# Loads of expert vectors spread over attention's units, attention's loops written out, per-tile waits, and early query rows

## The diff under test

- In layer 0's attention, the loops over batch rows are written out on SyncE, TensorE and ScalarE, so that `b` is a constant.
- SyncE issues the vector loads (`vec0`, `b3`) in parts of three or four granules after each of the 12 units' own loads, and no longer between the last shift stores.
- At the end of layer 0, VectorE waits for a tile's own semaphore `rows_loaded[t]`; the count `rows_picked`, which SyncE raised after issuing all loads, is gone.
- The first two query rows of layer 1's attention are loaded in the routing stage ahead of it, before the `u2` weights; `q_row` and its semaphores live longer for that.

```diff
--- before.py
+++ after.py
@@ -898,11 +898,16 @@
 
                 first_loads(sp, (2, 3))
                 store_shift(0, 0)
-                with sp.Fori(0, BATCH - 1) as b:
+                turns = (BATCH - 1) * GROUPS
+                for b in range(BATCH - 1):
                     for g in range(GROUPS):
                         store_shift(*after(b, g, 1))
                         sp.wait_ge(pv_done, b * (GROUPS * NS) + (g + 1) * NS + 2)
                         load(sp, b + 1, g)
+                        n = b * GROUPS + g
+                        load_vectors(sp, range(NGRAN * n // turns, NGRAN * (n + 1) // turns), vec0, 0, PER0, b3, f0_b3,
+                                     vecs_in0)
+
                 def first_steps(sp):
                     sp.wait_ge(scattered, 16 * 2 * NBLK)
                     experts = {}
@@ -914,11 +919,8 @@
                     for e in range(N_EXP):
                         sp.dma_start(w3[:, e], f0_w3[e].rearrange("(f p) g -> p f g", p=P)).then_inc(w3_in, 16)
 
-                store_shift(BATCH - 1, 1)
-                load_vectors(sp, range(NGRAN // 2), vec0, 0, PER0, b3, f0_b3, vecs_in0)
-                store_shift(BATCH - 1, 2)
-                load_vectors(sp, range(NGRAN // 2, NGRAN), vec0, 0, PER0, b3, f0_b3, vecs_in0)
-                store_shift(BATCH - 1, 3)
+                for g in range(1, GROUPS):
+                    store_shift(BATCH - 1, g)
                 first_steps(sp)
                 sp.wait_ge(shift_in, 32 * NU)
 
@@ -1061,7 +1063,7 @@
                 loaded(0, 1)
                 first_pass(uses, 0, 1, 0, HALFC)
                 unit(0, 0, has_last=False)
-                with pe.Fori(0, BATCH - 1) as b:
+                for b in range(BATCH - 1):
                     for g in range(GROUPS):
                         unit(*after(b, g, 1))
                 for g in range(1, GROUPS):
@@ -1097,7 +1099,7 @@
                 act.sem_inc(exp_done, 2)
                 act.sem_inc(o_out, 1)
                 unit(0, 0, has_last=False)
-                with act.Fori(0, BATCH - 1) as b:
+                for b in range(BATCH - 1):
                     for g in range(GROUPS):
                         unit(*after(b, g, 1))
                 for g in range(1, GROUPS):
@@ -1540,11 +1542,11 @@
             rstd = sb("rstd1", [P, 2, 2, QT], F32, c)
             eps_twice = sb("eps_twice", [P, 1], F32, c)
             rows_loaded = [sem(f"rows_loaded{i}_d", c) for i in range(NTILE)]
-            (wvo_ready, wvo_out, rows_picked, eps_set, att_turned, att_out, wo_ready, x1_out, sum_steps, norm_steps,
+            (wvo_ready, wvo_out, eps_set, att_turned, att_out, wo_ready, x1_out, sum_steps, norm_steps,
              moments_ready, dev_ready, xn_ready, xn_turned, xn_out, xm_ready, xm_turned, xm_out, g_ready, g_out,
              q_ready, k_ready, v_ready, q_out, k_out, v_out, x_added) = (
                 sem(f"{n}_d", c) for n in (
-                    "wvo_ready", "wvo_out", "rows_picked", "eps_set", "att_turned", "att_out", "wo_ready", "x1_out",
+                    "wvo_ready", "wvo_out", "eps_set", "att_turned", "att_out", "wo_ready", "x1_out",
                     "sum_steps", "norm_steps", "moments_ready", "dev_ready", "xn_ready", "xn_turned", "xn_out",
                     "xm_ready", "xm_turned", "xm_out", "g_ready", "g_out", "q_ready", "k_ready", "v_ready", "q_out",
                     "k_out", "v_out", "x_added"))
@@ -1561,9 +1563,6 @@
                 results_sent(sp, sends0)
                 for t in range(NTILE):
                     load_rows(sp, 0, picked, t, rows_loaded)
-                for t in range(NTILE):
-                    sp.wait_ge(rows_loaded[t], 32)
-                    sp.sem_inc(rows_picked, 1)
 
             @block.gpsimd
             def _(pool):
@@ -1709,7 +1708,7 @@
                                                 X[:, blocks_of(t), :], ALU.add))
                     sums.settle()
                     dve.sem_inc(x1_out, 1)
-                    dve.wait_ge(rows_picked, t + 1)
+                    dve.wait_ge(rows_loaded[t], 32)
                     for k in range(2):
                         for j in range(QT):
                             n = t * QT + j
@@ -1761,19 +1760,28 @@
             for e in range(N_EXP):
                 sp.dma_start(u2[:, e], f1_w2[e].rearrange("(f p) g -> p f g", p=P)).then_inc(u2_in, 16)
 
-        route(1, 2, *squarings(4, SQUARINGS + NROT - 1), sync=load_u2)
+        q_row = sb("q_row", [P, 2, T], F32, between)
+        q_in = [sem(f"q_in{i}") for i in range(2)]
+
+        def load_queries(sp, b):
+            sp.dma_start(q_row[:, b % 2], q_all[:, b * T:(b + 1) * T]).then_inc(q_in[b % 2], 16)
+
+        def load_early(sp):
+            for b in range(2):
+                load_queries(sp, b)
+            load_u2(sp)
+
+        route(1, 2, *squarings(4, SQUARINGS + NROT - 1), sync=load_early)
 
 
 
         with phase() as c:
-            q_row = sb("q_row", [P, 2, T], F32, c)
             p_sb = sb("p_sb", [P, 2, T], F32, c)
             p_t = sb("p_t", [P, 2, BLK, P], F32, c)
             top = sb("top", [P, BLK], F32, c)
             bias = sb("bias", [P, BLK], F32, c)
             den = sb("den", [P, BLK], F32, c)
             rden = sb("rden", [P, BLK], F32, c)
-            q_in = [sem(f"q_in{i}", c) for i in range(2)]
             (t_ready, t_out, dve_steps, s_ready, bias_ready, p_ready, y_ready, y_out, scattered, named) = (
                 sem(f"{n}_a", c) for n in ("t_ready", "t_out", "dve_steps", "s_ready", "bias_ready", "p_ready",
                                            "y_ready", "y_out", "scattered", "named"))
@@ -1797,9 +1805,6 @@
             @block.sync
             def _(sp):
                 assert BATCH == 4
-
-                def load(b, slot):
-                    sp.dma_start(q_row[:, slot], q_all[:, b * T:(b + 1) * T]).then_inc(q_in[slot], 16)
 
                 def vectors(grans):
                     load_vectors(sp, grans, vec1, FIRST1, PER1, b2, f1_b2, vecs_in1)
@@ -1812,12 +1817,10 @@
                         load_step_rows(sp, 1, s, xs1, rows_in1)
                         load_weights(sp, s, experts, u1, 0, (f1_w1,), u1_in)
 
-                load(0, 0)
-                load(1, 1)
                 vectors(range(NGRAN // 3))
-                for slot in range(2):
-                    sp.wait_ge(s_ready, (slot + 1) * BLK)
-                    load(2 + slot, slot)
+                for b in range(2):
+                    sp.wait_ge(s_ready, (b + 1) * BLK)
+                    load_queries(sp, b + 2)
                 vectors(range(NGRAN // 3, NGRAN))
                 first_steps()
```

## What the kernel has to compute

```python
xn = _layernorm(x)
x = x + _L0_attn_ref(xn, ...) + _L0_ffn_ref(xn, ...)   # 16 heads of 8, causal; 8 experts, top 2
xn = _layernorm(x)
x = x + _L1_attn_ref(xn, ...) + _L1_ffn_ref(xn, ...)   # 1 head of 128, causal; 8 experts, top 2, plus the "abel" branch

# _L0_attn_ref, the part that matters here
dot = jnp.einsum('bqhd,bkhd->bhqk', q, k)              # b = 4, h = 16, t = 1024, d = 8
dot = jnp.where(causal[None, None], dot, -jnp.inf)
attn = jax.nn.softmax(dot, axis=-1)
out = jnp.einsum('bhqk,bkhd->bqhd', attn, v).reshape(b, t, h * d)
return out @ Wo

# _L0_ffn_ref, for each expert e
y = _expert_ffn(x, w1[e], b1[e], w2[e], b2[e], wg[e], bg[e], w3[e], b3[e])
out = out + we[..., None] * y
```

## The kernel as it stood

| what | value |
|---|---|
| time, median of 3 runs | 1255.63 us (1255.3 to 1256.35) |
| the profiled execution | 1259.47 us, span 1257.8 us |
| mean granted TensorE clock | 0.920 of full speed |
| busy share of the span | PE 83%, DVE 65%, ACT 54%, POOL 27% |
| vector loads in layer 0's attention | 38 issued from 540.73 to 577.3 us, 40 from 580.24 to 617.0 us, so 1.9 us for a granule's pair |
| SyncE in the unit before the loop's turn | its own loads issued until 289.18 us, its next shift store at 298.05 us |
| loads of picked rows | 16, median 5.2 us from issue to landing |
| last exponential of layer 0's attention | 643 to 645 us |

### Its profile

How to read it: one execution, slowest core, us unless ns; L and a number is a source line. 1 busy time by engine, 2 the same in 40 slices (tenths; PEclk the granted TensorE clock), 3 DMA queues, 4 the chain that set the end, 5 groups by cost and what they waited for, 6 DMA issues and landing times. The chain is left out here.

```text
span 1257.8 us, 27570 instructions
## 1 busy us (share of the span) xinstructions
PE 1045.7 (83%) x8696; PEld 684.8 (54%) x8696; DVE 813.2 (65%) x2404; ACT 683.8 (54%) x1180; POOL 336.0 (27%) x444
## 2 busy tenths in 40 slices
PE   4765899998999899997579999927868887999865
PEld 3544234443443334333248999925556667999722
DVE  3654989987889799986018888629844443333157
ACT  0551056665666566665368888614424447777421
POOL 3001227720000000000002555511127731666500
PEclk9977589998999899998689999968889998999989
DMA  3585453333223221311335666250043344444051
GB/s 94 189 274 152 113 180 101 100 86 89 50 53 101 54 59 47 105 29 36 89 108 162 203 201 195 76 136 2 1 119 98 95 97 128 153 149 153 29 150 50
DMA packets 155481, 135.39 MB, mean 108 GB/s; under 512 B 27156, under 2 KB 136061, under 8 KB 155355
## 3 DMA queue, kind: packets, MB, share of 16 engines
q1 hardware_dynamic: 142164, 103.89, 30.2%
q0 software_dynamic: 11680, 29.36, 7.0%
q10 hardware_dynamic: 1510, 0.49, 0.2%
HBM read 82.74 MB, written 47.94 MB: 104 GB/s over the span
## 5 line engine op out<-in xcount | busy, mean ns | idle before, releaser
L1089 ACT ACTIVATE probs<-ps 128x1024 f32<-128x1024 f32 (+3 forms) x384 | 290.8, 812 | 219.5 <-PE ps L998 167.7
L1116 DVE CUSTOM_DVE_ANT_0 masked<-ps,strip_q 128x384 bf16<-128x384 f32 (+3 forms) x512 | 233.2, 485 | 38.6 <-PE ps L961 34.6
L961 PE MATMUL ps<-ks,qs 48*128 48x512 bf16 (+3 forms) x768 | 232.3, 351 | 16.5 <-DVE maxima L1116 7.0
L1221 POOL DMA_INDIRECT y_rows<-y,places x156 | 156.3, 1002 | 138.4 <-DVE y L1253 93.5
L1119 DVE TENSOR_REDUCE maxima<-ps 128x1 f32<-128x512 f32 x256 | 176.3, 689 | 23.9 <-PE ps L961 21.4
L1014 PE MATMUL ps<-probs,vs 128*32 128x256 f32 (+3 forms) x2048 | 181.1, 429 | 0.2 <-ACT o_sb L1079 0.2
L988 PE MATMUL ps<-qs,ks 51*128 51x512 bf16 (+3 forms) x768 | 151.7, 341 | 33.0 <-DMA qs<-shift_t 21.1
L961 PEld LDWEIGHTS ps<-ks,qs 48*128 48x128 bf16 x768 | 64.2, 94 | 186.8 <-DVE maxima L1119 55.6
L665 POOL DMA_INDIRECT x_slots<-XN,slot_of x128 | 125.5, 981 | 60.1 <-issue 37.5
L653 POOL DMA_DIRECT2D x_slots<-blank x6 | 9.1, 1545 | 280.4 <-PE ps L1014 135.7
L988 PEld LDWEIGHTS ps<-qs,ks 51*128 51x128 bf16 x768 | 45.3, 94 | 58.5 <-DMA qs<-shift_t 21.8
(11 more groups left out here) (244 smaller groups left out, 1800.7 us busy)
## 6 DMA issues: line engine op xcount, KB each, us to landing
x_slots<-blank POOLq DMA_DIRECT2D x6, 1872.0 KB, 13.3
w<-in_L_ffn_w_dram SPq DMA_DIRECT2D x86, 128.0 KB, 3.5
wg<-in_L_ffn_wg_dram SPq DMA_DIRECT2D x39, 256.0 KB
picked<-in_L_ffn_w_dram SPq DMA_DIRECT2D x39, 256.0 KB
v_padded<-vpad SPq DMA_DIRECT2D x8, 1024.0 KB, 5.0
vs<-v_padded SPq DMA_DIRECT2D x16, 512.0 KB
picked<-y_rows SPq DMA_DIRECT2D x32, 256.0 KB, 5.2
qk_parts<-parts SPq DMA_DIRECT2D x48, 128.0 KB
```

The lines of the kernel that those rows point to most:

```text
L961: pe.matmul(ps[:, bank, 0:w], qs[g][rows, a, qb * P:(qb + 1) * P], ks[g][rows, a, kt * TILE:kt * TILE + w], start=True, stop=True).then_in ...
L1089: act.activation(probs[:, s % 2, 2 * pair:2 * pair + 2, 0:w], ps[:, 2 + 2 * (k % 2):4 + 2 * (k % 2), 0:w], ACT.Exp)\
L1116: dve.tensor_tensor_reduce(masked[:, BANKS.index(bank), 0:w], ps[:, bank, 0:w], strip_q[:, TILE - w:], 1.0, NEG, ALU.add, ALU.max, accum_o ...
L1221: pool.indirect_dma_start(y_rows[layer], bass.IndirectOffsetOnAxis(ap=places[:, s % PLACES, j:j + 1], axis=0), y[:, s % 2, j, :], None, bo ...
```

## A guess before measuring

The prediction saw TensorE waiting in three places while nothing it computes is missing. Gains of 10.0 + 21.0 + 6.6 + 2.9 = 40.5 us leave 1215 us; one given back makes 1216 us, range 1209 to 1227.

## On the chip

Run time went down by 3.1%.

The changed kernel takes 1215.82 us (median of 4; 1212.66 to 1221.2) against 1255.55 us for the kernel before on the same chip: 0.9687 of it, 95% interval 0.9651 to 0.9723. The profiled execution took 1214.54 us, with a span of 1212.8 us. The profiled execution of the kernel before took 1259.47 us, 3.9 us above its median, so the two traces differ by 44.9 us where the medians differ by 39.7 us.

The account below looks back on a forecast made before the run.

Parts of the forecast that it names:

- two turns of attention's loop: Layer 0's attention: TensorE's and ScalarE's jump back costs 5.0 us at each of two turns; writing out gives 10.0 us.
- the last shift stores: End of layer 0's attention: vector loads ahead in SyncE's queue delay the shift stores; moving them gives 7.0 + 14.0 = 21 us.
- picked rows: End of layer 0: VectorE can start near 835.0 instead of 841.69 us, not waiting for all 16 loads' issue: 6.6 us.
- query rows: Start of layer 1's attention: loading the first query rows earlier brings the first scores forward by about 2.9 us.
- 1 us given back: Layer 0's attention: 1 us of the gain returned for vector loads that collide with a shift store.
- Spread loads: Layer 0's attention units: three or four granules, 1.9 us each, fit SyncE's free 8.9 us or more and cost nothing.
- The strongest way to a slower kernel: Layer 0's attention: granule issue takes twice as long, shift stores late some 6 us in twelve units: about 1287 us; slower 0.02.

## Review

### Why the prediction was right, and where its terms were off

The prediction was 1216 us, from four terms: 10.0 us for two turns of attention's loop, 21 us for the last shift stores, 6.6 us for picked rows, 2.9 us for query rows, and 1 us given back. The kernel took 1215.82 us.

**Main cause: the last shift stores.** It was said that SyncE's vector loads hold back the shift stores that TensorE needs for the last two units of layer 0's attention. This was right and is the largest part of the gain. ScalarE idled 8.18 and 15.26 us at the starts of those units before and 0.85 and 0.65 us after. With the vector loads alone put back there, the kernel took 1242.49 us, 26.7 us above the changed kernel; ScalarE again idled 7.05 and 16.28 us, and the stretch from the shift store ahead of unit (3,1) to the next stage's end grew by 23.5 us. The term was 21 us, and the two traces, before and after, differ by 24.8 us from the first exponential of unit (3,1) to the first load of picked rows. The waits themselves were worth 21.9 us: the prediction took off 1.2 us for an undisturbed start, which is the idle time of a step inside a unit (1.19 us in the trace before), while the undisturbed starts of units there stand at 0.78 to 0.85 us. What the term left out is what comes after a wait: in the kernel before, the last unit, which starts after the 15.26 us of waiting, took 24.1 us (621.18 to 645.24) and after the change 21.9 us (592.79 to 614.68), with the granted clock at 0.50 to 0.88 in its first 12 us before and at 1.00 after.

**Spread loads cost nothing in the units.** It was said that three or four granules fit behind a unit's own loads. This was right. With the loops of TensorE and ScalarE kept and the loads spread, the twelve units from (0,1) to (3,0) took 354.4 us, against 354.5 us in the kernel before without these loads. The strongest way to a slower kernel, a shift store late in all twelve units, did not come about, and the 1 us given back for loads that collide with a shift store shows in no trace.

**The loop's turns: right cause, wrong size.** It was said that each of two turns costs 5.0 us, on TensorE and ScalarE, and that nothing changes within a unit. The turn is TensorE's alone: the shift stores stood 33.70 and 33.53 us apart across the turns before; with only ScalarE's loop kept, they stood 28.65 us apart there too, and with only TensorE's loop kept, 33.2 us. The table has the stretch from unit (0,1) to unit (3,1), twelve units, in each trace, with the falls of the granted clock that don't belong to a turn:

| TensorE's code | kernel | stretch, us | falls |
|---|---|---|---|
| loop | before | 354.5 | 0 |
| loop | changed, both loops kept | 354.4 | 0 |
| loop | changed, TensorE's loop kept | 355.7 | 0 |
| written out | changed, later execution | 345.5 | 0 |
| written out | changed, row and query waits restored | 345.6 | 0 |
| written out | changed | 348.8 | 1 |
| written out | changed, vector loads at the end | 348.9 | 1 |
| written out | changed, ScalarE's loop kept | 350.8 | 2 |

Without a fall, writing out gives 354.5 - 345.6 = 8.9 us: the turns cost 5.0 and 4.8 us, and twelve units at 28.77 us, where they took 28.70 us, take 0.8 us back. One fall costs another 3.3 us (348.8 - 345.5), so the trace of the changed kernel shows 5.6 us of the 10.0 us. The medians agree with this size: the kernel with both loops kept stands 6.0 us above the changed kernel, and the one with TensorE's loop kept 4.6 us above the changed kernel timed beside it. The slower pace comes with ScalarE's written-out code: with ScalarE's loop kept a unit took 28.70 us (TensorE's kept too) or 28.65 us (TensorE written out), with ScalarE written out 28.9 or 28.77 us. Why is open. Twelve units at 28.65 us would take 343.8 us, against 345.5 us with both written out, so by this estimate writing out TensorE alone is worth 1.7 us more; the medians, 1219.07 us for that kernel and 1215.82 us for the changed one, don't show it.

**Picked rows: right cause, wrong size.** It was said that VectorE would start 6.6 us earlier, from 1.7 us for two issues and a median of 5.2 us to land. It started 3.54 us after the first issue where it had started 13.55 us after it, 10.0 us earlier, and the stage was 9.4 us shorter. With this wait and the late query rows restored, VectorE started 13.19 us after the first issue and the stage was 9.1 us longer. The median from issue to landing is over all 32 such loads of the kernel. In this burst, after the change, the times run from 2.7 to 5.5 us, and the 2.7 us are those of the load issued first, with no other load of the burst ahead of it.

**Query rows.** 2.9 us were foreseen, and from the start of the routing stage to the first scores the traces differ by 2.6 us (20.8 against 18.2 us). With the late load restored it was 22.7 us. The 1.9 us more than before lie behind the issue of the query rows: 5.17 us to the first scores against 3.25 us. So the size varies by some 2 us from one execution to another.

**Why the total was so close.** By the traces the terms were 24.8, 5.6, 9.4 and 2.6 us, 42.4 us in all, against 40.5 us foreseen: 4.4 us too much for the loop and 6.6 us too little for stores and rows nearly cancel. The close total is partly luck, the more so as the two traces differ by 45.0 us and the medians by 39.7 us; which stage holds these 5.3 us isn't known. The traces' further 2.2 us arise from layer 1's experts on, in code that the change leaves alone: this last stretch took 225.5 us before and 223.4 us after, and between 223.3 and 226.0 us in the six other kernels traced, so 2 us there come and go from one execution to another.

### What to carry to other kernels

Small loads in the queue of a transfer that the busiest engine needs hold it back until all of them are issued (1.9 us a pair here, 19 or 20 pairs), and what of that time passes the moment at which the transfer is due is lost: of some 73 us of issuing, 21.9 us. So look for them where an engine waits for a store that its producer made long ago, and put them where the queue has nothing due. When the wait for a burst of loads is moved to each load, size it by the first one's own landing, not by the median of all. A written-out loop is worth its turns less what its new pace costs, so compare the distance of like events across a turn and away from it, both before and after.

### What the runs showed of the hardware

**A turn of TensorE's loop.** The timeline of the kernel before shows nothing to wait for at the turn: here is TensorE's first matmul after it (the bracket is the idle time, and "issue" means that it waited for nothing that the profile shows):

```profile
308.52 0.61 PE L988 MATMUL ps<-qs,ks 51*128 51x512 bf16 x2 [3.02 <-issue]
```

After this gap the granted clock was 0.52 and 0.63 in the next two stretches of 4 us, so that 3.0 us of idle time became 5.0 us. The Trainium skill ("Runtime: NRT & Kernel Launch", Instruction fetch mechanics) says that instructions are fetched ahead in sequence, and that a taken branch to code outside the blocks held has to wait for its fetch. The 3.02 us at the turn agree with it, and so does the pace without turns in the written-out code; the fetch itself stands in no row here.

**The clock can fall without a long idle time.** Leave aside the falls that follow a wait for a late shift store. In five traces of kernels whose TensorE code was written out, the clock then fell to 0.50 inside attention's units five times for some 10 us or more (once in unit (0,0), whose code stands outside the loop in every kernel). In the 6 us before each of the five TensorE's longest idle time was 0.38 us. The four falls from unit (0,1) on began 11 to 12 us after the unit's first exponential, by the granted clock of windows of 4 us. In the three traces with TensorE's loop there was none in the twelve units besides the turns. The last unit is another matter: there the clock was low for some 3.4 us in one trace with TensorE's loop (0.50 from 608 to 610 us with both loops kept) and in two with written-out code, after idle times of at most 0.61 us, so falls of that short kind don't need the written-out code. In the stretch from some 7.5 to 13.5 us after a unit's first exponential TensorE was busy 4.83 of 6 us in the changed kernel and 5.22 in the one before, and between 4.83 and 4.89 us in all five kernels with the written-out code, between 5.17 and 5.22 us in the three with the loop; here are windows at equal places of one unit, first after and then before:

```profile
402.50:408.50 6.00, 4.83 (x45) 1.71 (x38) 5.50 (x19) 4.56 (x7) 0.00 (x0) 1.00 0.80 243
```

```profile
404.60:410.60 6.00, 5.22 (x42) 2.02 (x39) 5.63 (x21) 4.26 (x5) 0.00 (x0) 1.00 0.65 212
```

The Trainium skill ("TensorE: Matmul & The Clock Gate", A second HAM failure mode: psum-queue depth-cycling) describes a kernel in which TensorE idles briefly between groups of matmuls so often that the clock goes back and forth between half and full. Here TensorE waited once or twice in the 6 us before each long fall, so whether these falls are of that kind is not shown. That the written-out code brings them on is suggested by five traces against three and was not shown: the ten timed executions of the changed kernel lie between 1212.66 and 1223.78 us, the five with TensorE's loop kept between 1221.32 and 1228.73 us, and eleven of the kernel before, run with these, between 1253.89 and 1259.4 us.
